# Last layer: low-rank update added to its weights once on chip, operands loaded in attention's tail, norms and product tile by tile

### What is the reference?

```python
def _layernorm(x, axis=-1, eps=1e-05):
    m = jnp.mean(x, axis=axis, keepdims=True)
    v = jnp.var(x, axis=axis, keepdims=True)
    return (x - m) / jnp.sqrt(v + eps)

def _L1_ffn_ref(x, W, bias, A, Bf, coeffs, scales):   # x: 1024 x 512 (2 x 512 tokens), W: 512 x 512
    out = jnp.einsum('bsd,od->bso', x, W) + bias
    xa = jnp.einsum('bsd,erd->ebsr', x, A)             # A: 16 x 16 x 512
    w = coeffs * scales
    upd = jnp.einsum('ebsr,eor,e->bso', xa, Bf, w)     # Bf: 16 x 512 x 16
    return out + upd

x = _layernorm(x + _L0_attn_ref(x, ...))
x = _layernorm(x + _L0_ffn_ref(x, ...))
x = _layernorm(x + _L1_attn_ref(x, wq, wkv, wo))
x = _layernorm(x + _L1_ffn_ref(x, W, bias, A, Bf, coeffs, scales))
```

### What does the change do?

The last layer's low-rank update is multiplied out into its weights, W + A^T (w B), on chip: eight matmuls on single-precision operands into four banks, then added to W by VectorE and split into halves. A, B and the factors are loaded in attention (B and A into its two piece buffers, once the last piece is split; B is scaled by GpSimd there), and W into the place of attention's query weights once their last use is over. The split weights and the bias take over attention's key weights and one of its probability buffers, the banks are attention's. Norm, turn, product, bias, last norm and store are interleaved tile by tile; the norm is applied by ScalarE as x * rstd + shift instead of by VectorE, and GpSimd computes the shift with four small operations in place of two. `last_norm` and its Block fall away, and `lora_layer` is called at the end of `attention`.

Lines of `...` stand for removed lines of `lora_layer` and `last_norm`, which are printed above, and for the piece loads of attention, which are moved unchanged.

```diff
--- before.py
+++ after.py
@@ -1111,7 +1111,7 @@
         S = Space(nc, st)
         raw = [S.sb(f"araw{i}", [P, KD, 2 * P]) for i in range(2)]
-        wq, wk, wv, wo = ({x: S.sb(f"{name}_{x}", [P, KD, HID], R) for x in "hl"} for name in ("wq", "wk", "wv", "awo"))
+        wk, wv, wo = ({x: S.sb(f"{name}_{x}", [P, KD, HID], R) for x in "hl"} for name in ("wk", "wv", "awo"))
@@ -1126,7 +1126,11 @@
             S.sems("a_" + s, 2) for s in ("raw_full", "pj_ready", "pj_read", "s_ready", "s_read", "t_ready", "t_read", "mo_ready", "mo_read"))
         (hi_ready, w_ready, pj_hi, max_ready, inv_ready, scaled, t_hi, mix_hi, made) = (S.sem("a_" + s) for s in (
              "w_hi", "w_ready", "pj_hi", "max_ready", "inv_ready", "scaled", "t_hi", "mix_hi", "made"))
-        block = st.enter_context(nc.Block())
+        hand = Handed(S, raw, pj + sb_ + tbk + mo, wk, probs[NZ - 1])
+        query = ExitStack()
+        wq = {x: Space(nc, query).sb(f"wq_{x}", [P, KD, HID], R) for x in "hl"}
+        whole = ExitStack()
+        block = whole.enter_context(nc.Block())
         def groups(eng, stages):
@@ -1181,17 +1185,6 @@
         def split_of(kind, half):
             return PIECE_ORDER.index(APIECES.index((kind, half)))
...
         @block.gpsimd
         def _(pool):
@@ -1209,6 +1202,13 @@
                     after(pool, hi_ready, g, len(APIECES), i)
                     pool.tensor_tensor(dst(i, "l"), src(i), dst(i, "h").bitcast(F), ALU.subtract).then_inc(w_ready, 1)
             groups(pool, stages)
+            pool.wait_ge(hand.b_full, 32)
+            pool.tensor_tensor(hand.wcol[:, :], hand.factors[:, 0, :], hand.factors[:, 1, :], ALU.mult).then_inc(made, 1)
+            pool.wait_ge(made, 5)
+            for c in range(2):
+                pool.tensor_tensor(hand.B[:, c, :], hand.B[:, c, :], hand.wcol[:, c:c + 1].broadcast_to([P, HID]), ALU.mult).then_inc(hand.bw_ready, 1)
         @block.tensor
         def _(pe):
@@ -1380,118 +1380,229 @@
                 dve.tensor_scalar(probs[i % NZ][:, :], probs[i % NZ][:, :], rinv[:, i:i + 1], None, ALU.mult).then_inc(scaled, 1)
             groups(dve, stages)
-def lora_layer(nc, K, D):
+        query.close()
+        hand.W = S.sb("w1_raw", [P, KD, HID])
+        @block.sync
+        def _(sp):
...
+            sp.dma_start(hand.factors[:, :, :], D["factors"]).then_inc(hand.b_full, 16)
+            groups(sp, stages)
+            sp.wait_ge(w_ready, len(APIECES) * (AH // HG))
+            sp.dma_start(hand.B, D["bfT"].rearrange("(c p) o -> p c o", p=P)).then_inc(hand.b_full, 16)
+            sp.dma_start(hand.A, D["a1"].rearrange("(c p) d -> p c d", p=P)).then_inc(hand.a_full, 16)
+            pjw(sp, pj_ready, AH // HG - 1, "q", UNITS - 1)
+            sp.dma_start(hand.W[:, :, :], D["w1T"].rearrange("(k p) o -> p k o", p=P)).then_inc(hand.w_full, 16)
+        whole.close()
+        lora_layer(nc, K, D, hand)
+class TileNorm:
+    def __init__(self, S, name):
+        self.stats, self.mv = S.sb(name + "_stats", [P, NT, 6]), S.sb(name + "_mv", [P, NT, 2])
+        self.rstd, self.shift = S.sb(name + "_rstd", [P, NT]), S.sb(name + "_shift", [P, NT])
+        (self.stats_done, self.mv_ready, self.var_done, self.rstd_done, self.shift_ready, self.x_ready) = (
+            S.sem(name + "_" + s) for s in ("stats_done", "mv_ready", "var_done", "rstd_done", "shift_ready", "x_ready"))
+    def vector_stats(self, dve, x, t):
+        dve.bn_stats(self.stats[:, t, :], x).then_inc(self.stats_done, 1)
+        dve.wait_ge(self.stats_done, t + 1)
+        dve.bn_aggr(self.mv[:, t, :], self.stats[:, t, :]).then_inc(self.mv_ready, 1)
+    def pool_scale(self, pool, consts, run, first, last):
+        mean, var, rstd = self.mv[:, first:last, 0], self.mv[:, first:last, 1], self.rstd[:, first:last]
+        eps, power, minus = (consts[:, n:n + 1].broadcast_to([P, last - first]) for n in range(3))
+        pool.wait_ge(self.mv_ready, last)
+        pool.tensor_tensor(var, var, eps, ALU.add).then_inc(self.var_done, 1)
+        pool.tensor_tensor(mean, mean, minus, ALU.mult).then_inc(self.var_done, 1)
+        pool.wait_ge(self.var_done, 2 * run + 2)
+        pool.tensor_tensor(rstd, var, power, ALU.pow).then_inc(self.rstd_done, 1)
+        pool.wait_ge(self.rstd_done, run + 1)
+        pool.tensor_tensor(self.shift[:, first:last], mean, rstd, ALU.mult).then_inc(self.shift_ready, last - first)
+    def scalar_apply(self, act, x, t):
+        act.wait_ge(self.shift_ready, t + 1)
+        act.activation(x, x, ACT.Identity, scale=self.rstd[:, t:t + 1], bias=self.shift[:, t:t + 1]).then_inc(self.x_ready, 1)
+class Handed:
+    def __init__(self, S, raw, banks, w, bias):
+        self.banks, self.w, self.bias = banks, w, bias
+        self.factors, self.wcol = S.sb("factors", [P, 2, 2]), S.sb("wcol", [P, 2])
+        self.a_full, self.b_full, self.w_full, self.bw_ready = (S.sem("h_" + s) for s in ("a_full", "b_full", "w_full", "bw_ready"))
+        self.A, self.B = (r[:, :, :].rearrange("p k c -> p (k c)").rearrange("p (c o) -> p c o", c=2) for r in raw)
+def lora_layer(nc, K, D, hand):
     with ExitStack() as st:
         S = Space(nc, st)
         NA = NE1 * RANK1
         NC = NA // P
...
+        w, bias, consts = hand.w, hand.bias, S.sb("consts3", [P, 3])
+        nb, ob, wf = hand.banks[0:2], hand.banks[2:4], hand.banks[4:8]
+        before, last = TileNorm(S, "norm3"), TileNorm(S, "norm4")
+        bias_full, made, w_ready, w_sum, w_hi, w_lo = (S.sem("l_" + s) for s in ("bias_full", "made", "w_ready", "w_sum", "w_hi", "w_lo"))
+        turned, x_hi, x_lo, biased, o_ready, added = (S.sem("l_" + s) for s in ("turned", "x_hi", "x_lo", "biased", "o_ready", "added"))
+        stored = S.sem("stored_out")
         block = st.enter_context(nc.Block())
+        runs = [(0, 1), (1, 2), (2, 4), (4, NT)]
+        tile = lambda t: K.acc[:, t, :]
+        cols = lambda t: slice(t * P, (t + 1) * P)
+        in_k = lambda bank: bank[:, :].rearrange("p (k t) -> p k t", t=P)
         @block.sync
         def _(sp):
...
+            sp.dma_start(bias[:, :], row_on_all(D["bias1"])).then_inc(bias_full, 16)
+            for t in range(NT):
+                sp.wait_ge(last.x_ready, t + 1)
+                sp.dma_start(D["out"][t * P:(t + 1) * P, :], tile(t)).then_inc(stored, 16)
+            sp.wait_ge(stored, 16 * NT)
         @block.gpsimd
         def _(pool):
...
+            for n, value in enumerate((LN_EPS, -0.5, -1.0)):
+                pool.memset(consts[:, n:n + 1], value).then_inc(made, 1)
+            pool.wait_ge(made, 3)
+            for n, (first, end) in enumerate(runs):
+                before.pool_scale(pool, consts, n, first, end)
+            pool.wait_ge(bias_full, 16)
             for t in range(NT):
...
+                pool.wait_ge(turned, t + 1)
+                pool.tensor_tensor(tile(t), tile(t), bias[:, :], ALU.add).then_inc(biased, 1)
+                if t >= 2:
+                    last.pool_scale(pool, consts, t - 2, t - 2, t - 1)
+            for t in range(NT - 2, NT):
+                last.pool_scale(pool, consts, t, t, t + 1)
+        @block.tensor
+        def _(pe):
+            def whole(k):
+                for c in range(NC):
+                    done = pe.matmul(wf[k][:, :], hand.A[:, c, k * P:(k + 1) * P], hand.B[:, c, :], start=c == 0, stop=c == NC - 1)
+                done.then_inc(w_ready, 1)
+            def turn(t):
+                pe.wait_ge(before.x_ready, t + 1)
+                if t >= 2:
+                    pe.wait_ge(x_lo, t - 1)
+                for k in range(KD):
+                    done = pe.transpose(nb[t % 2][:, k * P:(k + 1) * P], K.acc[:, t, k * P:(k + 1) * P], K.ident[:, :])
+                done.then_inc(turned, 1)
+            def project(t):
+                pe.wait_ge(x_lo, t + 1)
+                if t >= 2:
+                    pe.wait_ge(added, t - 1)
+                for k in range(KD):
+                    if t == 0:
+                        pe.wait_ge(w_lo, k + 1)
+                    done = split3(pe, ob[t % 2][:, :], [((K.xh[:, k, cols(t)], K.xl[:, k, cols(t)]), (w["h"][:, k, :], w["l"][:, k, :]))],
+                                  first=k == 0, last=k == KD - 1)
+                done.then_inc(o_ready, 1)
+            pe.wait_ge(hand.a_full, 16)
+            pe.wait_ge(hand.bw_ready, NC)
+            whole(0)
+            whole(1)
+            turn(0)
+            whole(2)
+            turn(1)
+            whole(3)
+            for t in range(NT):
+                project(t)
+                if t + 2 < NT:
+                    turn(t + 2)
         @block.scalar
         def _(act):
...
+            def x_high(t):
+                act.wait_ge(turned, t + 1)
+                act.activation(K.xh[:, :, cols(t)], in_k(nb[t % 2]), ACT.Copy).then_inc(x_hi, 1)
+            def w_high(k):
+                act.wait_ge(w_sum, k + 1)
+                act.activation(w["h"][:, k, :], hand.W[:, k, :], ACT.Copy).then_inc(w_hi, 1)
```

(91 more changed lines are left out.)

### Where does the old version spend its time?

The page is one execution under the profiler, slowest core; times in us unless marked ns, Lnnn a source line. Parts: engine busy times, 40 slices in busy tenths (PEclk is TensorE's granted clock), DMA queues, the critical chain, the costliest instruction groups (busy, mean ns, idle before and its releaser), DMA issues. The chain is left out here.

```text
span 3145.1 us, 52412 instructions
## 1 busy us (share of the span) xinstructions
PE 2953.6 (94%) x17032; PEld 2265.7 (72%) x17032; DVE 1863.5 (59%) x3177; ACT 1777.8 (57%) x3110; POOL 995.5 (32%) x939
## 2 busy tenths in 40 slices
PE   3499999999999999999999977899999999999967
PEld 2377777777777777777777746788888888888854
DVE  4266767666666667677666664455555555555543
ACT  1277777786776777777867741444344443444420
POOL 0235344445354353444453442211020110201002
PEclk9699999999999999999999987899999999999988
DMA  1201001101110010011011000110010100101000
GB/s 67 89 31 51 31 29 39 37 31 36 37 38 29 31 52 30 29 38 37 31 36 38 15 25 14 54 41 32 22 47 20 40 27 27 47 13 47 0 31 27
DMA packets 58955, 109.59 MB, mean 35 GB/s; under 512 B 25584, under 2 KB 31600, under 8 KB 58736
## 3 DMA queue, kind: packets, MB, share of 16 engines
q1 hardware_dynamic: 58736, 106.78, 10.3%
HBM read 100.92 MB, written 5.83 MB: 34 GB/s over the span
## 5 line engine op out<-in xcount | busy, mean ns | idle before, releaser
L729 DVE SCALAR_TENSOR_TENSOR hs<-pj,cw,hs 128x511 f32<-128x511 f32 (+2 forms) x384 | 287.4, 748 | 156.6 <-ACT hs L659 147.4
L1322 ACT ACTIVATE probs<-a_s,nmax 128x128 f32<-128x128 f32 (+3 forms) x256 | 135.4, 529 | 381.5 <-DVE nmax L1359 380.9
L822 POOL TENSOR_TENSOR yb<-hst,cf 128x512 f32<-128x512 f32 x128 | 139.2, 1087 | 584.9 <-ACT hst L692 578.5
L73 PE MATMUL pj<-xh,whs_h 128*128 128x512 f32 x512 | 229.0, 447 | 51.1 <-POOL whs_l L815 41.3
L765 DVE TENSOR_TENSOR M<-M,cbm 128x512 f32<-128x512 f32 x256 | 240.5, 981 | 6.2 <-ACT M L701 4.5
L73 PE MATMUL ob<-wo_h,gh 128*128 128x512 f32 x512 | 234.0, 457 | 3.1 <-issue 1.7
L697 ACT ACTIVATE M<-lb 128x512 f32<-128x512 f32 x256 | 152.7, 597 | 118.6 <-PE lb L594 117.9
L755 DVE TENSOR_TENSOR xdt<-tb,cf 128x512 f32<-128x512 f32 x128 | 88.5, 692 | 214.1 <-issue 174.3
L75 PE MATMUL pj<-xh,whs_l 128*128 128x512 f32 x512 | 204.9, 400 | 0.0
L74 PE MATMUL pj<-xl,whs_h 128*128 128x512 f32 x512 | 203.5, 397 | 0.0
L75 PE MATMUL ob<-wo_h,gl 128*128 128x512 f32 x512 | 202.7, 396 | 0.0
(11 more groups left out here) (282 smaller groups left out, 8305.3 us busy)
## 6 DMA issues: line engine op xcount, KB each, us to landing
raw<-in_scan_pieces SPq DMA_DIRECT2D x96, 512.0 KB, 3.3
araw<-in_attention_pieces SPq DMA_DIRECT2D x64, 512.0 KB, 3.3
nrow<-scratch_n_row SPq DMA_DIRECT2D x384, 2.0 KB
raw<-in_bc_pieces SPq DMA_DIRECT2D x16, 256.0 KB, 2.7
scratch_coef<-coef SPq DMA_DIRECT2D x1, 2112.0 KB, 9.6
cf<-scratch_coef SPq DMA_DIRECT2D x16, 132.0 KB, 2.2
x_raw<-in_xT SPq DMA_DIRECT2D x1, 2048.0 KB, 7.9
acc<-in_x SPq DMA_DIRECT2D x1, 2048.0 KB, 14.2
```

The source lines that it names most:

```text
L73: pe.matmul(out, sh, mh, start=first and i == 0, stop=False)
L729: dve.scalar_tensor_tensor(out[:, shift:], bank[:, 0:SEQ - shift], w[:, 3 - shift:4 - shift], out[:, shift:], ALU.mult, ALU.add).then_inc( ...
L822: pool.tensor_tensor(yb[i % 4][:, :, :], hst[i % 2][:, :, :], coef(half, SKIP, 0), ALU.mult).then_inc(skip_ready, 1)
L1322: act.activation(probs[i % NZ][:, :], sb_[i % 2][:, 0:width], ACT.Exp, bias=nmax[:, i:i + 1], accum_out=rsum[:, i:i + 1]).then_inc(s_read[ ...
```

### How fast was the old version?

| what | value |
|---|---|
| time, median of 3 runs | 3148.81 us (3148.38 to 3149.05) |
| the profiled execution, its own time | 3146.86 us |
| its span in the profile | 3145.1 us |
| mean granted TensorE clock, share of full speed | 0.968 |
| TensorE busy / VectorE / ScalarE / GpSimd, of the span | 94% / 59% / 57% / 32% |
| low-rank product `l_a`, 48 matmuls | from 3081.85 to 3094.4 us |
| dense and low-rank output product `l_o`, 8 tiles | from 3094.4 us, one tile each 4.48 us |
| last norm, first statistics to last apply | from 3131.42 to 3142.7 us |

### What was expected?

TensorE was taken to set the pace ahead of the last attention group, unchanged; behind attention's last add, terms summing to 46 us replace 94 us. The forecast was 3102 us, range 3095 to 3112.

### Did it help?

The edit saved 1.5% of the run time.

| | before | after |
|---|---|---|
| time, median | 3148.60 us (4 runs, 3147.70 to 3149.05) | 3101.21 us (4 runs, 3100.00 to 3102.40) |
| span of the profiled execution | 3145.1 us | 3099.1 us |
| attention's last add ends | 3051.06 us | 3054.94 us |
| from there to the end | 94.0 us | 44.2 us |
| low-rank product `l_a` | 12.6 us | none |

The kernel is faster by 47.4 us, ratio 0.9851 (95% interval 0.9838 to 0.9863). Behind attention's last add 49.8 us are gone (94.0 - 44.2), and attention's last add itself ends 3.9 us later.

What follows compares the result with a forecast made beforehand.

Steps and rivals of the forecast that it cites:

- Ready for the first output product 7.5 us after attention's last add, with 7 us of weight matmuls mostly under the first norms: Start of the last layer: first product ready about 7.5 us after the add; 4 x 1.75 = 7 us of weight matmuls added.
- Tile 0 drawn out to 5 us by VectorE's queue: First output tile: VectorE's queue of weight sums, low halves and statistics stretches it to 5 us.
- 2.5 us idle before tile 2 can be turned: Early in the output tile loop: a 2.5 us idle stretch before the turn of tile 2.
- Seven tiles and six turns in 24 us: Rest of the output tile loop: seven tiles at 2.75 us plus six turns at 0.6 to 1.1 us, 24 us.
- The lower clock: First tiles of the output loop: TensorE may work them at the lower clock, as before, for 1 to 4 us.
- GpSimd nearly a second limit, at 3 us per tile against TensorE's 3.4: Output tile loop: bias add of 1.3 us and four small scale operations, some 3 us per tile, against TensorE's 3.4.
- Last output add to the end in 7 us: End of the kernel: a last add, statistics, scale, apply and store take 7 us.
- Removed: the 12.6 us low-rank product, 14 us of low-rank matmuls in the output product, 8.4 us of waiting for loads: Behind attention's last add: the change removes 12.6 us of product, 8 x 1.75 = 14 us of matmuls and 8.4 us of waiting.
- TensorE's work ahead of the last layer stays as it is: Ahead of the last attention group: TensorE sets the pace and its work is unchanged, so the change acts only behind it.
- strongest way to the other side: In attention: new loads and buffer places disturb its groups, each losing 7 us, for about 3158 us; slower by over 0.2% 0.02.

### Why was the prediction right, and where it was not?

The kernel before spent 94.0 us behind attention's last add, and the kernel after spends 44.2 us. The prediction forecast 46 us for that stretch and 3102 us in all; 3101.21 us were measured, 47.4 us less than before. **The main cause is that the stretch behind attention's last add shrank by 49.8 us, as four things that stood one after the other in it were removed or put side by side: the low-rank product, the loads, the first norm with its turns, and the last norm. None of them alone carries the gain.** With the fold of the low-rank update into the weights done alone, the stretch took 78.7 us, 15.3 less than before. Taken back one at a time from the changed kernel, the early loads (with the early scaling of B) cost 8.4 us (52.6 against 44.2), the interleaving of the first norm and its turns with the product 7.4 us (51.6), and the interleaving of the last norm 8.3 us (52.5). These four make 39.4 of the 49.8 us. The other 10 us belong to no part alone. Most of them have a likely place: done alone, the fold puts its scaling, weight products and sums in series ahead of the norm, whose first statistics came 9.1 us later than before, and its output product starts at the lower clock, 2.5 us more; in the changed kernel the weight work runs while the first tiles are normalised, and the product starts at the full clock. That this is where they went is argued from the traces. No run put the fold together with one other part only, none kept everything but the fold, and none took back the norm's application by ScalarE or the four small operations of GpSimd.

The prediction was a sum of stretches from attention's last add to the end, beside what the change removes and what it leaves alone. Term by term:

- *Ready for the first output product 7.5 us after attention's last add, with 7 us of weight matmuls mostly under the first norms.* Measured 7.9 us, and 7.1 us of weight matmuls (3.67 + 1.72 + 1.73 in the chain of waits). Weight matmuls, norm and turns of the first two tiles overlap as forecast. TensorE came from attention with a gap of only 1.2 us, and its granted clock was 1.00 here.
- *Tile 0 drawn out to 5 us by VectorE's queue.* It took 4.1 us (3062.83 to 3066.94).
- *2.5 us idle before tile 2 can be turned.* Measured 2.24 us. The chain of waits of the kernel after (start, length, what) shows why: VectorE takes the statistics of tile 3 only behind the last low half of the weights, and GpSimd computes the scales of tiles 2 and 3 in one go.

```profile
3065.32 0.60 DVE wk_l L1573
3065.92 0.61 DVE norm_stats L1421
3066.54 0.02 issue
3066.56 0.19 DVE norm_mv L1423
...
3067.24 0.71 POOL norm_rstd L1434
...
3068.31 0.82 ACT acc L1440
3069.14 0.04 issue
3069.18 0.90 PE a_pj L1509 x3
```

- *Seven tiles and six turns in 24 us.* Measured 23.7 us (3069.18 to 3092.90), of which the first 3.2 us ran at half the clock, 1.2 GHz, behind the 2.24 us gap. The turn was over-sized: a turn of four transposes takes 0.44 us between its neighbours at the full clock, not 0.6 to 1.1. The row that the forecast read, 1.12 us, ran at the lower clock, and even at the full clock the record of a turn, 0.60 us, is longer than the time it adds. The lower clock, which the forecast named but gave no place in the sum, took back what the turns saved.
- *GpSimd nearly a second limit, at 3 us per tile against TensorE's 3.4.* Over-sized, like TensorE's 3.4, which was 3.20: its bias add and four small operations are 2.5 us per tile, and when the whole last norm was taken out of the loop the output adds stayed 3.20 us apart. TensorE was the limit.
- *Last output add to the end in 7 us.* Measured 6.2 us (3092.90 to 3099.1).
- *Removed: the 12.6 us low-rank product, 14 us of low-rank matmuls in the output product, 8.4 us of waiting for loads.* VectorE now idles 0.32 us where it idled 8.43 us. With the fold alone the product was gone and the tiles were 2.72 instead of 4.48 us apart, 8 x 1.76 = 14.1 us. All three were sized right. A matmul on single-precision operands takes 0.87 us (two of the weight matmuls took 1.73) against 0.23 for one of `split3` with the same 512 columns, a factor of 3.8. The Trainium skill ("FP8 and Floating Point Precision", TensorE Precision Notes) says that true FP32 takes four passes through the array; the trace's ratio agrees.
- *TensorE's work ahead of the last layer stays as it is.* This step failed. Its instructions stayed, their time did not: attention's last add ended at 3054.94 us instead of 3051.06. From the first statistics of attention's norm to that add, all four kernels with the changed attention took 1103.97 to 1104.27 us. The four others, two of them the old attention and two the old attention with a single part of the change, took 1099.95 to 1100.91 us. Between the kernels before and after, 0.9 us of the 4.0 lie ahead of attention's first output add, where three of the four others are also 0.7 to 0.9 us above the kernel before, so most of this does not come with the change. Another 0.8 us lie in a pace of 65.97 instead of 65.91 us per half group, over 14 of them, and 2.3 us in attention's tail, where the granted clock differs. The windows of the tail follow, kernel before first, then the kernel after. The columns are the stretch, its length, busy us (and records) of TensorE, its weight loads, VectorE, ScalarE and GpSimd, then TensorE's granted clock, DMA share and GB/s.

```profile
3020.00:3030.00 10.00, 7.01 (x27) 5.26 (x27) 4.76 (x14) 3.71 (x11) 0.00 (x0) 0.66 0.00 0
3030.00:3042.20 12.20, 7.89 (x32) 6.49 (x33) 2.95 (x7) 2.36 (x6) 0.00 (x0) 0.86 0.00 1
```

```profile
3021.60:3031.60 10.00, 7.43 (x27) 5.51 (x27) 4.47 (x13) 3.33 (x10) 0.00 (x0) 0.66 0.00 0
3031.60:3046.10 14.50, 9.79 (x32) 7.93 (x33) 3.33 (x10) 2.73 (x6) 0.00 (x0) 0.65 0.00 1
```

Both have 32 TensorE records in the second row, but at a clock of 0.65 instead of 0.86 they take 1.9 us longer, and the engine is idle for 4.7 us instead of 4.3. In windows of 2 us the last stretch at a granted clock of 0.50 is one window long in the kernel before (3034.6 to 3036.6) and four windows long in the kernel after (3036.2 to 3044.2). From attention's last output add at the steady pace to the first of its tail it took 43.9 us in each of the four kernels with the changed attention and 41.6 us in each of the four others. What moves the low stretches stays open: it is not the loads in the tail (without them the stretch took 1104.24 us), not the place of the query weights (1100.65 us) and not the order of the code (1100.91 us), each taken alone. Not tried were the added buffers and semaphores and the combination.

That the total was met within 1 us is partly luck. The forecast's own terms give 94 - 46 = 48 us less than 3148.81, which is 3100.8 us; no term stands for the 1.2 us up to its 3102. Against the terms two misses then partly cancelled: the last layer was 1.8 us shorter than the forecast 46 us, and attention 3.9 us longer than its forecast of no change. That makes 3102.9 us, and the 1.7 us down to 3101.21 come nearly all from the profiled executions: that of the kernel before took 3146.86 us, 1.95 below the 3148.81, and that of the kernel after 3100.85 us, 0.36 below its median. The size of the gain does not hang on this: the stretch behind attention alone was forecast as 48 us shorter and was 49.8 us shorter. The forecast's strongest way to the other side was that new loads and buffer places cost each of attention's groups 7 us. Attention did get longer, but by 0.06 us per half group and 2.3 us once, and neither the loads nor the place of the query weights alone caused it.

### What carries over to other kernels?

A tail of short stages behind a long TensorE stage is worth reading as one chain: here it was cut from 94 to 44 us, and no single one of the four parts, as measured, gave more than a third of the gain. Folding a small update into the weights pays where it runs beside something else; in series, its own preparation took back 9.1 of the 26.7 us it removed, and a start at the lower clock 2.5 more. Before sizing a new tile loop from a trace, take the distance between starts at the clock that the loop will run at, and expect that an idle gap may be paid twice, once by the wait and once by a lower clock behind it, as the 2.24 us gap was here and the 1.2 us gap was not.

### What did the runs show of the hardware that was not expected?

- A gap of 2.24 us was followed by matmuls 0.43 us apart for 3.2 us (granted clock 0.50 there, that is 1.2 GHz), and four weight matmuls took 5.45 us after 7.75 us of idling but 3.67 us after 1.20 us. The Trainium skill ("TensorE: Matmul & The Clock Gate", Wait — 56ns, not 53.3ns?) gives 426.7 ns start to start at 512 columns cold and 215.7 ns warm; the traces agree with the first at 0.43 us and show 0.23 us for the second.
- The same attention code took 1104.0 to 1104.3 us in four kernels and 1100.0 to 1100.9 us in four others, although it began at times up to 5.4 us apart (first statistics between 1950.31 and 1955.67 us). In these eight profiles, one for each kernel, the difference goes with the program and not with the moment at which it runs. Its cause was not found.
- On GpSimd an addition or multiplication on 128x1 took 0.19 us and on 128x4 0.20 us, the power 0.55 us on 128x1, 0.70 on 128x2 and 1.01 on 128x4: the power costs about 0.15 us more for each further element in a row, the others hardly any.
